# The order of the convolution's taps in a state-space mixer: tile by tile in place of alternating

**Profile.** How to read it: one execution, slowest core, us unless ns; L and a number is a source line. 1 busy time by engine, 2 the same in 40 slices (tenths; PEclk the granted TensorE clock), 3 DMA queues, 4 the chain that set the end, 5 groups by cost and what they waited for, 6 DMA issues and landing times. The chain is left out here.

```text
span 3321.7 us, 66112 instructions
## 1 busy us (share of the span) xinstructions
PE 2889.5 (87%) x24456; PEld 2396.6 (72%) x24456; DVE 2032.5 (61%) x3288; ACT 1344.6 (40%) x2468; POOL 1086.6 (33%) x1280
## 2 busy tenths in 40 slices
PE   0674658999999999999999999669999999999999
PEld 0673546777777777777777777537888888888888
DVE  7784669788877888778887888353332233222332
ACT  1113525555555555555555555352322222222321
POOL 3551204455444554455444555401000000000000
PEclk9999879999999999999999999889999999999999
DMA  2038622333333333333333333250000000000000
GB/s 59 0 51 211 210 71 97 102 118 89 110 96 102 102 107 100 97 111 99 100 104 99 106 101 101 58 172 14 14 14 14 27 14 14 14 16 25 14 14 14
DMA packets 132928, 247.71 MB, mean 75 GB/s; under 512 B 16000, under 2 KB 83200, under 8 KB 132352
## 3 DMA queue, kind: packets, MB, share of 16 engines
q1 hardware_dynamic: 130304, 234.78, 24.5%
q10 hardware_dynamic: 2304, 8.42, 0.7%
HBM read 195.96 MB, written 47.19 MB: 73 GB/s over the span
## 5 line engine op out<-in xcount | busy, mean ns | idle before, releaser
L968 PE MATMUL m_pi<-m_xn,w_hi 128*128 128x257 f16 x4608 | 818.9, 282 | 24.2 <-DMA m_xn<-scratch_xn 16.3
L968 PE MATMUL m_pi<-m_xn,w_lo 128*128 128x257 f16 x2304 | 645.6, 280 | 0.0
L968 PEld LDWEIGHTS m_pi<-m_xn,w_hi 128*128 128x128 f16 x4608 | 441.5, 100 | 133.0 <-issue 39.5
L1265 DVE SCALAR_TENSOR_TENSOR m_acc<-m_xb,m_cw,m_acc 128x257 f32<-128x257 f32 x960 | 466.9, 554 | 88.3 <-ACT m_acc L1107 88.3
L1283 DVE TENSOR_TENSOR_SCAN m_dec<-m_dec,m_ident 128x386 f32<-128x386 f32 x512 | 460.0, 939 | 0.0
L1705 ACT ACTIVATE f_sg<-f_pg,ws_ug 128x257 f32<-128x257 f32 x256 | 122.2, 477 | 749.3 <-PE f_pg L1620 749.1
L1757 DVE SCALAR_TENSOR_TENSOR f_mid<-f_pu,ws_ug,f_sg 128x257 f32<-128x257 f32 x256 | 124.2, 485 | 461.1 <-PE f_pu L1620 461.1
L1620 PE MATMUL f_pg<-f_x,ug_hi 128*128 128x257 f16 x2048 | 359.5, 276 | 16.7 <-issue 9.8
L1620 PE MATMUL f_pu<-f_x,ug_hi 128*128 128x257 f16 x2048 | 358.4, 275 | 12.4 <-issue 12.4
L968 PE MATMUL m_pi<-m_yn_hi,o_hi 128*128 128x257 f16 x1024 | 283.1, 276 | 18.2 <-POOL m_yn_lo L1393 18.2
L1389 POOL TENSOR_TENSOR m_sq<-m_sq 128x257 f32<-128x257 f32 x128 | 84.4, 659 | 615.2 <-ACT m_sq L1168 615.2
(11 more groups left out here) (230 smaller groups left out, 5367.0 us busy)
## 6 DMA issues: line engine op xcount, KB each, us to landing
m_dec<-scratch_a SPq DMA_DIRECT2D x128, 772.0 KB, 4.3
p_wst<-in_W_in SPq DMA_DIRECT2D x16, 576.0 KB, 5.6
m_rs<-scratch_rs SPq DMA_DIRECT2D x64, 129.0 KB, 3.4
p_hb<-scratch_h SPq DMA_DIRECT2D x16, 514.0 KB, 6.4
scratch_xn<-p_xsp ACTq DMA_DIRECT2D x16, 514.0 KB, 5.9
m_xn<-scratch_xn SPq DMA_DIRECT2D x16, 514.0 KB, 5.9
m_hb<-scratch_h SPq DMA_DIRECT2D x64, 128.5 KB, 4.0
scratch_h<-m_h SPq DMA_DIRECT2D x64, 128.5 KB, 4.0
```

The source lines that it names most:

```text
L968: ins = nc.tensor.matmul(dst, w(k), x(k), start=k == 0 and m == 0, stop=k == k_tiles - 1 and m == 2)
L1265: STT(out=acc[:, slot, j, :], in0=xb[:, slot, j, k:k + L], scalar=cw[:, c + j, k:k + 1], in1=acc[:, slot, j, :], op0=ALU.mult, op1=ALU.add ...
```

**Starting point.**

| | us |
|---|---|
| time before, median of 3 runs (lowest to highest) | 3322.14 (3318.63 to 3322.94) |
| the profiled execution's own time | 3323.56 |
| its span in the trace | 3321.7 |
| TensorE busy | 2889.5 (87%) |
| VectorE busy | 2032.5 (61%) |
| of that, the convolution's taps (960) | 466.9, mean 0.554 each |
| VectorE idle ahead of the taps, ended by ScalarE's write of `acc` | 88.3, 116 times |
| ScalarE idle ahead of the silu of x, ended by the taps | 288.4, 111 times |

**Computes.**

```python
zxbcdt = (hidden_states @ W_in + b_in) * mup_vector
xBC = zxbcdt[..., D_SSM:D_SSM + CONV_DIM]
xBC_t = jnp.transpose(xBC, (0, 2, 1))
conv = lax.conv_general_dilated(xBC_t, conv_w[:, None, :], (1,), [(K - 1, 0)],   # K = 4, one filter per channel
                                dimension_numbers=('NCH', 'OIH', 'NCH'), feature_group_count=CONV_DIM)
xBC = jnp.transpose(jax.nn.silu(conv + conv_b[None, :, None]), (0, 2, 1))
x  = xBC[..., :D_SSM]                       # 2048 channels, 8 groups
Bm = xBC[..., D_SSM:D_SSM + G * S]          # 256 channels
Cm = xBC[..., D_SSM + G * S:]               # 256 channels
```

**Modification.** The two loops of `convolve` change places: all three taps of the pair's first tile are issued, then all three of the second. The wait for ScalarE becomes one per tile (before: one for both tiles, ahead of the first tap). The counts on `convolved` are adapted, so that each tap still waits for the one before it on the same tile. The number of instructions and their operands stay the same.

```diff
             def convolve(p, slot, c, tile):
 
-                dve.wait_ge(tile_free, tile + 2)
-                for k in (2, 1, 0):
-                    for j in range(2):
+                for j in range(2):
+                    dve.wait_ge(tile_free, tile + j + 1)
+                    for k in (2, 1, 0):
                         if k < 2:
-                            dve.wait_ge(convolved, 6 * p + 2 * (1 - k) + j + 1)
+                            dve.wait_ge(convolved, 6 * p + 3 * j + 2 - k)
                         STT(out=acc[:, slot, j, :], in0=xb[:, slot, j, k:k + L], scalar=cw[:, c + j, k:k + 1],
                             in1=acc[:, slot, j, :], op0=ALU.mult, op1=ALU.add).then_inc(convolved, 1)
```

**After the run.** Run time stayed within half a per cent, up by 0.36%.

The changed kernel took 3332.85 us, the median of 6 runs (3330.26 to 3340.72), against 3322.47 us before (6 runs): ratio 1.0036, 95% interval 1.0023 to 1.0048 (ratios here are taken over all the runs of two kernels, so they differ a little from the quotient of the medians). That is 10.4 us slower, inside the forecast range and 4.9 us above the forecast of 3328.

The account below looks back on a forecast made before the run. VectorE and TensorE were taken to limit the mixer's eight units in turn. Losses of 1.1 us less about 0.6 gave +0.5 us per sequence, +8 us over 16, shaded to +6: 3328 us, range 3314 to 3342.

Parts of the forecast that it names:

- Dependent taps 0.51 us apart: Convolution: a tap behind the one it needs follows 0.51 us later, not 0.40; six take 2.92 us, 0.45 more.
- Two VectorE-bound units: Per sequence, two units limited by VectorE that did not wait for the second tile: each loses 0.45 us.
- The third: A third VectorE-bound unit, which waited 0.49 us, can save only that: loses 0 to 0.45, say 0.2 us.
- The units under the output projection: Units where TensorE also does the output projection: VectorE waits up to 4.12 us for transposes, so change 0.
- The last unit: Last unit of a sequence: chained C, B and x start earlier; x ends about 0.6 us earlier, perhaps 1.0.
- Shading +8 down to +6: Whole kernel: the summed +8 us lowered to +6, since the last unit may save up to 1.0 us.
- The other side: Convolution: dependent taps follow at 0.40 us, nothing lost, last unit's 1.0 saved: 16 us, 3306 us; faster given 0.15.
- the sum: Per sequence: 1.1 us lost in three units, last unit about 0.6 earlier, together +0.5; 16 sequences, +8 us.

**Why the prediction was right.**

Main cause: putting the three taps of a tile in a row (chained) makes the second and the third wait for the one just issued. Two such taps start 0.52 us apart, against 0.40 when taps of two tiles alternate, and a convolution of six grows from 2.44 to 2.94 us where nothing is waited for. In the three units of a sequence in which VectorE is the limit this goes straight into the time (+0.41, +0.50 and +0.49 us); starting early gives some back in the last unit alone, where the last tap comes 0.40 us sooner. That the order and not the additional wait is to blame is shown by two kernels: alternating taps with a wait per tile took 3312.48 us against 3319.57 of the kernel before (ratio 0.9972, 0.9962 to 0.9983), and chained taps with a single wait 3377.12 us. The second unit of a sequence, in which VectorE is busy nearly throughout, took 11.69 us with chained taps whether they had one wait or two, and 11.19 with alternating taps whether they had one wait or two. Every tap signals in both orders, and waits on the count as often; no run leaves that wait out, so what of the 0.12 us is the semaphore's is open.

Point by point:

- *Dependent taps 0.51 us apart (0.48 long and a gap of 0.03, read from two dependent instructions of the setup), six in 2.92.* Right, also in its parts: 0.52, with a gap of 0.036, and 2.94.
- *Two VectorE-bound units lose 0.45 us each.* Right: 0.41 and 0.50. That VectorE runs there with little or no gap is not so in the first of them: in 12 of the 16 sequences before it stood still for 1.5 to 1.9 us at the start of the loop, waiting for nothing that the profile shows. It did so after the change too, so the longer taps still came on top.
- *The third loses 0 to 0.45 us, say 0.2, since it waited 0.49 for the second tile.* Too small. The wait was read from one sequence in which TensorE ran part of the unit at the lower clock (granted 0.86 on the mean) and was busy 9.42 of its 9.43 us; such a unit loses nothing, as the forecast allowed. But seven of the 13 middle sequences had no wait there, 8.84 us for the unit, and 9.33 after. The median lost 0.49 and the mean 0.34.
- *The units under the output projection give nothing.* Right: the medians of these four units are equal to 0.01 us, though 25 of the 58 us by which VectorE's wait for tiles fell (88.3 to 30.6) stood in them (summed from its timelines).
- *The last unit ends about 0.6 us earlier, perhaps 1.0.* The direction was right, and with the change in this unit alone the kernel took 3313.76 us against 3319.57, 0.18% less. The size was too large: its last tap came 0.40 us earlier with the whole change and 0.50 with the change in this unit alone. The forecast let x end 1.50 us behind its second tile at best, but after one wait of 1.05 us the 18 chained taps run without another, in 9.2 us, 0.51 each: the chain itself had become the limit, and took back most of the 1.8 us less waiting in this unit. That the unit shortened by 0.52, near the forecast, is in part luck: a pause of about 0.3 us that stood behind it in most sequences, which the forecast did not have, also went away. Shading +8 down to +6 for the possible 1.0 went the wrong way.
- *The other side: dependent taps at 0.40, 3306 us.* This did not happen. The Trainium skill, page "VectorE: DVE Perf Modes", section "The DRAIN you can't avoid", says that a semaphore after each of eight copies costs no more than one after the last. No run here tests that, since both orders signal after every tap. It would be misread as a promise that a chain is free: what is paid for here is waiting on the instruction just issued, 0.52 against 0.40 us.

So the sum, put together again from what was measured, is 0.41 + 0.50 + 0.49 - 0.52 = +0.88 us per sequence in place of +0.5. That is 14 us for 16 sequences; the median sequence of the trace grew by 0.71, or 11 us, and the runs showed 10.4. Two terms were mis-sized, the third unit and the last, and both, like the shading, made the forecast too low, so they did not cancel; the mechanism held.

**What to carry to other kernels.**

On VectorE, interleave independent chains: two accumulations that alternate hid here the wait for their own last result, 0.12 us for each tap of 128 x 257 values that follows the one it needs. To start early on data that comes in pieces, split the wait and keep the alternation: that kernel came out at 0.9972 of the kernel before, where the chained order had come out at 1.0036. And read idle time by stage: of the 58 us less waiting, 25 stood in units whose time did not change at all, and 28 in the last unit, where the longer chain ate most of it.

**What the runs showed that was not expected.**

TensorE's granted clock moved with a change on VectorE, but not with the order of the taps by itself. Its mean was 0.963 to 0.969 in the six runs of the changed kernel and 0.963 to 0.967 in 20 of the kernel before. With chained taps and one wait it was 0.947 to 0.953, and that kernel lost 57.5 us where some 30 were forecast from the taps.

Nor does a lower clock always cost. The third unit of a sequence took 8.83 us with alternating taps and 9.33 with chained ones when 1.00 was granted in it. Where part of it ran at the lower of the two levels it took 9.4 us (0.84 to 0.90, the kernel before), up to 10.57 (0.75 to 0.76, alternating taps with two waits) or 11.4 (0.82, chained taps with one wait). The changed kernel had three such sequences among its 16, with 10.0 us at 0.78 to 0.79, but three others had 0.83 to 0.85 and still 9.33 us. Each of these spreads is from one profiled execution. What TensorE's waits in these kernels do to the clock was not tried: its longest wait for the silu behind the convolution was 2.5 us ahead of the transposes in the kernel before, in the changed one and in the one with a single wait alike.
